# A graph-network kernel on one Trainium2 core: the old edge state is transposed by a load from DRAM, and not by TensorE and ScalarE

## The diff under test

In the sorted edge steps the eight transposes and the copy are gone. The SyncE queue issues one more DMA for each group, ahead of the load of the matrix `oht`: a transposing load of the group's 256 KB from DRAM directly into `eT`, which now has four buffers. It takes the 512 rows in the order (partition, tile), as they lie in DRAM, so the six first-layer matmuls read `eT` with a stride of four elements (8 bytes) and write PSUM in the order (tile, partition). TensorE waits for this DMA where it waited for ScalarE's copy. The load of `st_in` stays, and no longer waits for transposes.

```diff
--- before.py
+++ after.py
@@ -145,7 +145,7 @@
         rows = [take(TPG * H, F16).rearrange("p (t c) -> p t c", t=TPG) for _ in range(R)]
         q_at = cut[0]
         q_win = [take(H, F16) for _ in range(R)]
-        eT = [take(GE, F16).rearrange("p (k e) -> p k e", k=2) for _ in range(2)]
+        eT = [take(GE, F16).rearrange("p (k e) -> p k e", k=2) for _ in range(R)]
         oh = [take(GE // 4, F8) for _ in range(R)]
         oht = [take(GE // 4, F8) for _ in range(R)]
         nv = [take(2 * TPG) for _ in range(2)]
@@ -1013,10 +1013,8 @@
                     k8 = g % R8
                     if g >= R8:
                         sp.wait_ge(S("new"), c(g - R8, s))
-                        sp.wait_ge(S("transposed"), c(g - R8, s))
                     elif s:
                         sp.wait_ge(S("new"), c(latest(g, R8), s - 1))
-                        sp.wait_ge(S("transposed"), c(latest(g, R8), s - 1))
                     if s:
                         sp.wait_ge(S(f"out{g % R}"), 16 * self.ring(s - 1, 0, g))
                     sp.dma_start(st_in[k8].rearrange("p t c -> p (t c)"), state[g, :, :]).then_inc(S(f"st{k8}"), 16)
@@ -1027,6 +1025,7 @@
                         sp.wait_ge(S("h"), c(g - R, s))
                     elif s:
                         sp.wait_ge(S("h"), c(latest(g, R), s - 1))
+                    sp.dma_start(eT[k], state[g, :, :].rearrange("p (t c) -> (p t) c", t=TPG), transpose=True).then_inc(S(f"et{k}"), 16)
                     sp.dma_start(oht[k].bitcast(F32), matrices[g, :, GE // 4:GE // 2]).then_inc(S(f"q{k}"), 16)
 
                 def load_rows(g):
@@ -1134,12 +1133,20 @@
                                               rows[k][:, t, p * H + half * D:p * H + half * D + D], ident16[:, :],
                                               start=False, stop=False, skip_group_check=True)
                     x.then_inc(S("src"), 1)
-                    pe.wait_ge(S("eT"), c(i, off))
+                    if self.wide:
+                        pe.wait_ge(S("eT"), c(i, off))
+                    else:
+                        pe.wait_ge(S(f"et{k}"), 16 * self.ring(s, i, off))
                     for half in range(2):
                         cols = slice(half * D, (half + 1) * D)
                         for w, p in ((w1_hi, 0), (w1_hi, 1), (w1_lo, 0)):
-                            x = pe.matmul(ps_h(k2)[:, half, :], w[:, cols], eT[k2][:, p, :],
-                                          start=False, stop=w is w1_lo, skip_group_check=True)
+                            if self.wide:
+                                x = pe.matmul(ps_h(k2)[:, half, :], w[:, cols], eT[k2][:, p, :],
+                                              start=False, stop=w is w1_lo, skip_group_check=True)
+                            else:
+                                x = pe.matmul(ps_h(k2)[:, half, :].rearrange("m (t q) -> m t q", t=TPG), w[:, cols],
+                                              eT[k][:, p, :].rearrange("c (q t) -> c t q", t=TPG),
+                                              start=False, stop=w is w1_lo, skip_group_check=True)
                     x.then_inc(S("h"), 1)
 
                 def output(i, off):
@@ -1196,11 +1203,8 @@
                 node_hidden, node_output, node_tables_of = node.pe_parts(pe, s)
                 if s:
                     pe.wait_ge(ND("plo"), NT * s)
-                turn(0, 0)
-                turn(0, 1)
                 for g in range(G1):
                     hidden(0, g)
-                    turn(0, g + 2)
                     output(0, g - 1)
                     node_sums(0, g - LAG - 3)
                 output(0, G1 - 1)
@@ -1304,11 +1308,8 @@
             def fast_act(self, act, s, node):
                 silu, turned, squares, high = self.act_parts(act, s)
                 node_hidden, node_output, node_tables_of, normalise = node.act_parts(act, s)
-                turned(0, 0)
-                turned(0, 1)
                 for g in range(G1):
                     silu(0, g)
-                    turned(0, g + 2)
                     squares(0, g - 1)
                     high(0, g - LAG - 1)
                 squares(0, G1 - 1)
```

## The computation

```python
edge_attr = _swish(edge_attr_raw @ enc_W + enc_b)             # [50000, 128]
for _ in range(STEPS):                                        # STEPS = 4
    e_in = concatenate([edge_attr, x[src], x[dst]], axis=-1)  # [50000, 384]
    e_upd = _layernorm(_swish(e_in @ eW1 + eb1) @ eW2 + eb2, eg, ebeta)
    edge_attr = edge_attr + e_upd
    agg = segment_sum(edge_attr, dst, num_segments=3125)
    n_in = concatenate([x, agg], axis=-1)
    x = x + _layernorm(_swish(n_in @ nW1 + nb1) @ nW2 + nb2, ng, nbeta)
```

## Where the time went without the edit

| | before |
|---|---|
| median of 3 runs (lowest to highest) | 3183.02 us (3182.62 to 3183.99) |
| time of the profiled execution | 3184.4 us |
| its span | 3182.6 us |
| TensorE (PE) matmul busy | 2600.6 us, 82% |
| VectorE (DVE) busy | 2345.6 us, 74% |
| ScalarE (ACT) busy | 2092.0 us, 66% |
| GpSimd (POOL) busy | 1650.4 us, 52% |
| DMA packets, data | 492919, 578.06 MB |
| mean granted TensorE clock | 0.954 of 2.4 GHz |

### One profiled run, no edit

The page is one execution under the profiler, slowest core; times in us unless marked ns, Lnnn a source line. Parts: engine busy times, 40 slices in busy tenths (PEclk is TensorE's granted clock), DMA queues, the critical chain, the costliest instruction groups (busy, mean ns, idle before and its releaser), DMA issues.

```text
span 3182.6 us, 86038 instructions
## 1 busy us (share of the span) xinstructions
PE 2600.6 (82%) x28086; PEld 1902.2 (60%) x28086; DVE 2345.6 (74%) x6778; ACT 2092.0 (66%) x5559; POOL 1650.4 (52%) x1679
## 2 busy tenths in 40 slices
PE   2665788888897788888888688888888688888886
PEld 1332566666664566666665566666665466666664
DVE  6886577777785477777786377777786378887777
ACT  3775667777774577777774477777774477777774
POOL 1445666666630666666640666666640566666650
PEclk9666999999999899999999899999999899999998
DMA  4777566666653576767653576766663555555550
GB/s 119 243 244 224 174 207 208 207 209 207 207 163 129 156 208 208 209 205 210 206 178 116 154 211 204 211 206 210 206 189 108 148 168 166 170 164 169 166 154 25
DMA packets 492919, 578.06 MB, mean 182 GB/s; under 512 B 82399, under 2 KB 341724, under 8 KB 492446
## 3 DMA queue, kind: packets, MB, share of 16 engines
q1 hardware_dynamic: 417198, 366.82, 37.4%
q0 software_dynamic: 75264, 205.62, 22.3%
HBM read 428.62 MB, written 144.35 MB: 180 GB/s over the span
## 4 chain that ended last, share of the span: by engine, by line
PE 73%; issue 12%; DVE 5%; DMA 3%; another core or an unknown queue 2%; ACT 2%; SPq 1%; DVEq 1%; POOL 0%; ACTq 0%; POOLq 0%
PE psum L1157 17%; PE psum L1141 15%; PE psum L1133 14%; PE psum L1125 6%; PE psum L1105 5%; PE psum L1173 5%; PE psum L1152 3%; PE psum L1579 2%; DMA arena<-attr_p 2%; PE psum L1618 2%; PE psum L1592 1%; DMA state<-arena 1%; DMA arena<-state 1%; DVEq L885 0%
## 5 line engine op out<-in xcount | busy, mean ns | idle before, releaser
L1082 POOL DMA_INDIRECT arena<-node_tables,idx_all x1568 | 1529.2, 975 | 1266.6 <-remote 675.1
L1351 DVE SCALAR_TENSOR_TENSOR arena<-psum,arena 128x1024 f16<-128x1024 f32 x392 | 480.0, 1225 | 614.1 <-ACT psum L1245 411.7
L1244 ACT ACTIVATE arena<-psum 128x1024 f16<-128x1024 f32 x392 | 401.7, 1025 | 661.9 <-PE psum L1141 423.1
L1133 PE MATMUL psum<-ident,arena 128*128 128x128 f16 x6272 | 536.0, 220 | 259.6 <-issue 250.5
L1157 PE MATMUL psum<-w_hi,arena 128*128 128x128 f16 x6272 | 635.4, 220 | 36.2 <-issue 24.9
L1133 PEld LDWEIGHTS psum<-ident,arena 128*128 128x128 f16 x6272 | 391.9, 98 | 392.2 <-issue 369.3
L1157 PE MATMUL psum<-w_lo,arena 128*128 128x128 f16 x3136 | 565.6, 219 | 11.1 <-issue 4.3
L1157 PEld LDWEIGHTS psum<-w_hi,arena 128*128 128x128 f16 x6272 | 499.8, 98 | 66.2 <-issue 57.3
L1387 DVE SCALAR_TENSOR_TENSOR arena<-arena 128x128 f32<-128x128 f32 x1568 | 490.4, 347 | 4.3 <-DVE arena L288 0.4
L1259 ACT ACTIVATE arena<-psum 128x128 f32<-128x128 f32 x1568 | 413.2, 279 | 97.3 <-remote 86.6
L1141 PE MATMUL psum<-arena,w_hi 128*128 128x512 f16 x1568 | 471.1, 382 | 7.3 <-issue 7.3
(11 more groups left out here) (172 smaller groups left out, 3359.6 us busy)
## 6 DMA issues: line engine op xcount, KB each, us to landing
state<-arena SPq DMA_DIRECT2D x392, 256.0 KB, 3.8
arena<-state SPq DMA_DIRECT2D x392, 256.0 KB
arena<-matrices SPq DMA_DIRECT2D x784, 64.0 KB
arena<-node_tables SPq DMA_DIRECT2D x784, 64.0 KB
node_tables<-arena SPq DMA_DIRECT2D x100, 256.0 KB, 2.3
arena<-node_tables,idx_all POOLq DMA_INDIRECT x1568
arena<-rel_rows SPq DMA_DIRECT2D x98, 128.0 KB, 3.9
matrices<-arena SPq DMA_DIRECT2D x98, 128.0 KB, 3.7
```

Source lines behind the costliest of these rows:

```text
L1082: pool.indirect_dma_start(out=rows[k][:, t, :], out_offset=None, in_=p_table, in_offset=bass.IndirectOffsetOnAxis(ap=idx_all[:, g, t:t + 1 ...
L1133: x = pe.matmul(ps_h(k2)[:, half, t * P:(t + 1) * P], rows[k][:, t, p * H + half * D:p * H + half * D + D], ident16[:, :], start=False, st ...
L1244: act.activation(hh[k2], ps_h(k2), ACT.Silu).then_inc(S("hh"), 1)
L1351: dve.scalar_tensor_tensor(hl[k2], ps_h(k2), 1.0, hh[k2], ALU.mult, ALU.subtract).then_inc(S("hl"), 1)
```

## Timing with the edit

Run time went up by 0.64%.

The changed kernel takes 3202.89 us (median of 8 runs, 3199.00 to 3204.63); the kernel before took 3182.24 us beside it. The ratio is 1.0064, interval 1.0053 to 1.0075: about 20 us slower. The span of the profiled execution is 3199.4 us, 16.8 us more than before.

What follows compares the result with a forecast made beforehand. It took TensorE to set the pace in the edge stages: 392 groups at 0.45 to 0.47 us save 176 to 184 us, floor about 3000 us; with 20 to 30 us given back to late DMAs, 3030 us, range 2995 to 3400.

Steps and rivals of the forecast that it cites:

- TensorE sets the pace in the edge stages: Edge stages: TensorE takes 6.51 us a group, so removing the transposes saves 0.45 to 0.47 us, 176 to 184 us in all.
- the group that the prediction read: Edge stages, from 901.09 to 907.60: one group taking 6.51 us, its chain on TensorE all the way.
- the DMA engines would have room, at 1.5 us of their time a group: Added transposing load: 512 rows of 512 bytes at 47 ns add 1.5 us, making 6.0 us a group.
- the alternative named for a slower kernel: Transposing load: 1024 pieces of 256 bytes, 3.0 us, time about 3590 us; a good third together with the half-speed read.
- TensorE would read the strided state at full speed: First-layer matmuls in edge stages: the six keep their 1.29 us when reading strided `eT`.
- half speed was named as a way to a slower kernel: Strided `eT` read: six matmuls cost 1.29 us more, about 3500 us; a good third together with the 256-byte pieces.
- latency is hidden by issuing the load about four groups ahead: Transposing load in edge stages: issued about four groups ahead, so its own latency should be hidden.

## Looking back

### Why the prediction was wrong

It said 3030 us, faster; the time was 3202.89 us, 0.64% slower. The main cause is that TensorE, whose work was removed, did not set the pace: GpSimd's gathers did.

**That TensorE sets the pace in the edge stages, and so 0.45 to 0.47 us a group would count in full: this step failed, and it is the main cause.** In the middle of a step, where a group took 6.37 us, the pace is set by GpSimd's gathers, four indirect DMAs of 0.975 us for each group. Taking one of the four away, with TensorE's work unchanged, took the kernel from 3178.26 to 2735.69 us and a group to 5.07 us, which is what TensorE needs for its own work. Halving the bytes of each gather left the time alone (ratio 0.9997), so it is how many gathers GpSimd works through and not their traffic. Removing the transposes and the copy with nothing in return gave 34 us (3144.04), not 176 to 184. GpSimd's timeline in the kernel before shows the cadence (start, duration, and at the end the idle time before it):

```profile
904.18 0.95 POOL L1082 DMA_INDIRECT arena<-node_tables,idx_all  x1 [0.87 <-remote]
905.44 0.95 POOL L1082 DMA_INDIRECT arena<-node_tables,idx_all  x1 [0.32 <-issue]
907.35 0.95 POOL L1082 DMA_INDIRECT arena<-node_tables,idx_all  x1 [0.96 <-remote]
908.61 0.96 POOL L1082 DMA_INDIRECT arena<-node_tables,idx_all  x1 [0.31 <-issue]
910.56 0.98 POOL L1082 DMA_INDIRECT arena<-node_tables,idx_all  x1 [0.99 <-remote]
```

Two gathers back to back, then a wait of about 0.95 us, twice a group: 904.18 to 910.56 is 6.38 us, the pace of the middle of a step. In the kernel's code the waits before the first and the third gather of a group are for semaphores that TensorE's matmuls update (gathered rows used, output made). GpSimd's busy share of 52% hid this: 3.9 us of each group are gathers, and the other 2.5 us are issue gaps and waits that belong to the same loop. The chain of waits hid it too, as it stayed on TensorE and called the holes in its runs, 0.92 us in the group that the prediction read, "issue".

**That the DMA engines would have room, at 1.5 us of their time a group: mis-sized.** The load is moved as 1024 pieces of 256 bytes and not 512 of 512. The hardware queue's share rose from 39.9% to 72.3% of 400 us and 16 engines, over 63 groups about 2.06 us a group. That lies between the 1.5 us assumed and the 3.0 us of the alternative named for a slower kernel (1024 pieces at 47 ns), and fills the engines (share 1.03). The alternative had the pieces right and their price wrong: 47 ns was the mean over packets of all sizes, and in the traces a packet of 256 bytes took 30 ns, one of 512 bytes 28 and one of 2048 bytes 100. Its time was also added up wrongly, as 3183 + 392 x 1.0 is 3575 us and not 3590. The load did not make the kernel wait openly for DMAs, but it cost about as much as the removal brought: the changed kernel with a contiguous read ran at 6.39 us a group (ratio 1.0020), the one without turning and without this load at 6.27 (0.9892), about 40 us between them. With a plain load of the same bytes in the changed kernel, the DMA share was 0.79 and the ratio 0.9944, so it is the transposing form that costs and not the bytes. Whether it costs by filling the DMA engines or by SyncE's longer issue (1.25 us for 0.43) was not tried apart. The Trainium skill, page "DMA: Bandwidth & Descriptors", section "Latency and other measured facts", states an effective 261 GB/s for DMA transposes with a non-contiguous middle dimension. Here 256 KB in 2.06 us of all engines' time is about 127 GB/s, beside other traffic, so in this case the measured rate is about half of that figure. The plain load took (51.7 - 39.9)% of 400 us over 63 groups, 0.75 us.

**That TensorE would read the strided state at full speed: failed, though half speed was named as a way to a slower kernel.** Six matmuls take 2.71 us with a stride of 8 bytes and 1.29 without, at a granted clock of 1.00 in both: 0.45 for 0.215 us each. The time given for it, 3500 us, was wrong as well, since it added the cost to a pace that TensorE did not set. With the transposes kept, in the kernel before, the strided read raised the time to 3246.52 us (ratio 1.0218) and not by the 560 us that 1.42 us a group would make. In the changed kernel it cost about 14 us, in the last groups of each step, where no gather runs. There VectorE set the pace before (busy 4.43 of 4.47 us), and with the slower read TensorE does (busy 6.03 of 6.03 us): the last three groups of a step take 17.7 us where they took 14.0, about 15 us in four steps. The Trainium skill, page "SBUF — State Buffer", section "Door 1: The DMA port swizzle", states that reads run at full bandwidth while at least two fall in a 16-byte line; here two 2-byte elements fall in each line and the rate was halved, so for TensorE's moving data this case disagrees.

**That latency is hidden by issuing the load about four groups ahead:** held; no wait for the transposing load stands among TensorE's waits.

The balance: removing the transposes and the copy, -34 us; the transposing load on full DMA engines, about +40; the strided read at the ends of steps, about +14. Together about +20 us, the measured 0.64%. These are differences between neighbouring runs, so their sum has to fit. An independent check is the changed kernel with a plain load: the kernel without transposes and without the load (0.9892) plus the strided read (0.0044) gives 0.9936, and it measured 0.9944 (0.9927 to 0.9961).

### What to carry to other kernels

When an engine's work is removed, ask first what a group costs where a suspect is absent: the last groups of each step, without gathers, took 4.5 to 5.1 us before any change, against 6.37 in the middle. That showed that the middle waited for something else, though not that TensorE was next in line: at the ends it was VectorE. A chain that stays on one busy engine is no proof that this engine sets the pace; holes named "issue" inside its runs of short instructions, and a helper engine that repeats one rhythm with that same period, are signs against it. Price a transposing load by the pieces that it moves in (here 256 bytes, 30 ns each), and a strided read on TensorE by what it measured (here 0.45 us for 0.215), before they are traded for transposes that may have been nearly free (here 34 of 3178 us).

### What the runs showed that was not expected

TensorE's semaphore updates come late, by the trace, while GpSimd works through a pair of gathers. From the semaphore events of the traces (400 to 900 us), the median delay from the recorded end of a unit's last matmul to its update, and from the end of GpSimd's last burst of gathers to that update:

```
                       gathered rows   hidden layer   output matmuls
before: delay          2.68 us         1.46 us        2.31 us
before: after burst    0.65 us         0.73 us        0.71 us
strided alone: delay   1.40 us         0.014 us       0.014 us
```

Before, most of these updates came 0.6 to 0.8 us after a burst, whenever their matmul had ended, and the next burst began 0.2 to 0.3 us later; VectorE's and ScalarE's, where the trace has the event, came after about 0.01 us. Such a loop gives 2 x (2.22 + 0.94) us = 6.32 us a group (burst and idle time between bursts, medians). It would also explain the holes in TensorE's runs, if TensorE stands while its updates are held; this is argued from the times and was not tried. With the strided read alone, where TensorE sets the pace, most updates are not held. Nor are they with three gathers a group: there the median delay is 0.014 us for the gathered rows and for the output matmuls. The ends of matmuls in a trace are modelled, so part of a delay can be the record's. What holds the updates stays open, and so does why the transposes, and the transposing load in their place, each stretch the cadence by 0.1 us a group. A kernel without the wait between the two pairs of gathers, which would test the loop directly, was not run.
